# Layer 0's last queries ahead of the turned heads, the output products behind them, and h1 turned behind the products of values

## The chip, the core and the metric

The kernel runs on one core of one Trainium2 chip. The metric is the device time of one execution in microseconds; lower is better. The kernel before takes 1187.78 us (median of 3 runs, 1187.69 to 1188.09). The core's engines work from queues of their own, each in program order, and wait for each other by semaphores: TensorE (PE, matmuls), VectorE (DVE), ScalarE (ACT), GpSimd (POOL), and SyncE (SP), which issues the DMAs.

## The reference

Two layers of graph attention over 32 graphs of 256 nodes with 256 features, float32. Each layer normalises, applies a relu, attends under the graph's adjacency, projects, and adds the result to its input. Layer 0 has 8 heads of 64 and a second, affine layer norm inside; layer 1 has 4 heads of 64.

```python
def _L0_gnn_ref(x, graph_mask, gamma, beta, w_qkv, w_out, b_out):
    mu = jnp.mean(x, axis=-1, keepdims=True)
    var = jnp.mean(jnp.square(x - mu), axis=-1, keepdims=True)
    h = (x - mu) * jax.lax.rsqrt(var + LN_EPS) * gamma + beta
    q, k, v = jnp.split(h @ w_qkv.T, 3, axis=-1)
    ...
    scores = jnp.einsum('bihd,bjhd->bhij', q, k) * SCALE
    scores = jnp.where((graph_mask | eye)[:, None], scores, MIN_SCORE)
    out = jnp.einsum('bhij,bjhd->bihd', softmax(scores), v)
    return out.reshape(bsz, seq_len, INNER) @ w_out.T + b_out
...
h = jnp.maximum(_layernorm(x, axis=-1), 0.0)
x = x + _L0_gnn_ref(h, adj, ...)        # 8 heads
h = jnp.maximum(_layernorm(x, axis=-1), 0.0)
x = x + _L1_gnn_ref(h, adj, ...)        # 4 heads, no inner norm
```

## The kernel before

**Tiles.** A graph's 256 nodes are two tiles of 128 partitions (T = 2), its 256 features two chunks (K = 2). Products that need float32 accuracy are made of three matmuls of a high and a low part each (hi x hi, hi x lo, lo x hi). So each such operand passes from PSUM through ScalarE, which copies the high part, and VectorE, which subtracts it to make the low part.

**Turns and steps.** The program runs over turns n = -1 to 33. A turn has three steps S = 3n, 3n+1 and 3n+2, each of four heads: in steps 3n and 3n+1 the two halves of layer 0's heads of graph n, in step 3n+2 the four heads of layer 1 of graph n-1. A step's work is spread over the steps behind it: `score(S)` makes the scores (L757), VectorE's `take_scores` adds the mask and finds the maxima (L508) and their shifts (L502), ScalarE's `exps` exponentiates (L391), VectorE's `invert` takes reciprocals of the sums (L522), GpSimd's `normalize` multiplies (L303). One step later `turn_probs(S)` transposes the heads on TensorE (L774) and ScalarE copies them (L400); two steps later `attend(S)` multiplies by the values (L732), ScalarE's `attended_high` (L407) and VectorE's `attended_low` (L528) split the result.

**Jobs.** Between these stand the jobs, each in one of three PSUM banks that `JOBS` assigns, with the graph that a job works on as an offset: `qk0` 0 to 3 (layer 0's queries and keys, a pair of heads each; split by L421 and L591), `v0` 0 and 1 (values, L428), `out0` (layer 0's output products), `turn0` and `turn1` (transposes of the normalised rows h0 and h1, L854), `qk1` and `v1` (layer 1), `out1`. All other products are made at L782. A job's bank is free again when its reader has counted `job_drained`.

**The path from `out0`.** `out0` of graph n-1 runs in step 3n. VectorE adds its residual: x_mid (L615), finds its moments (L535, L539), GpSimd's `scale1` makes ln_scale (L310, L313), VectorE's `norm1_apply` makes h1 in two operations (L580). `turn1` transposes h1 in step 3n+1, ScalarE copies it with a relu (h1T_hi, L425), VectorE makes h1T_lo (L599), and `qk1` and `v1` use both.

**Order.** Every engine's order is written out by hand in the loop over n at the end of its block: nothing is scheduled at run time. An engine that waits holds up all that stands behind it in its own loop. On VectorE in step 3n that is: the scores, then inverts with `qk0` 2, `out0` (x_mid), the moments, the other inverts, `norm1_apply`, `make_mask1` (L647), and `qk0` 3 last. On GpSimd `scale1` stands between the normalisations of step 3n, and `add_bias0` (L340, x and the bias for graph n's x_mid) heads step 3n+1.

Of the kernel before, what the change touches and what calls it, by code (L numbers as in the profile page):

```python
# [20 lines left out]
def graph_attention(nc, x, adj, w0, wo0, w1, wo1, gamma, beta, bias0, bias1, out):  # L21
# [21 lines left out]

    def step_exists(S):
        n, u = divmod(S, STEPS)
        return exists(n) if u < 2 else exists(n - 1)

    def steps_before(S):
# [2 lines left out]


    JOBS = {
# [3 lines left out]
    }  # L57
    BANKS = 3
    SPLIT = ("qk0", "qk1", "turn0", "turn1")
# [33 lines left out]
    with ExitStack() as ctx:  # L93
# [191 lines left out]
        @block.gpsimd  # L285
        def _(pool):
            pool.memset(identity[:, :], 0.0).then_inc(cleared, 1)
            pool.memset(minus_half[:, :], -0.5).then_inc(cleared, 1)
            pool.memset(eps_tile[:, :], EPS).then_inc(cleared, 1)
            pool.memset(off_diagonal[:, :, :], MASKED).then_inc(cleared, 1)  # L290
            pool.wait_ge(cleared, 4)
            pool.affine_select(out=identity[:, :], in_=identity[:, :], compare_op=ALU.not_equal, fill=1.0,
                               base=0, pattern=[[-1, P]], channel_multiplier=1).then_inc(constants, 1)
            pool.affine_select(out=off_diagonal[:, :, :], in_=off_diagonal[:, :, :],
                               compare_op=ALU.not_equal, fill=0.0, base=0, pattern=[[P, T], [-1, N]],
                               channel_multiplier=1).then_inc(constants, 1)

            def normalize(S, h):
                if not step_exists(S):
                    return  # L300
                pool.wait_ge(inverse_written, HEADS * steps_before(S) + h + 1)
                head = probs[:, S % 2, h, :, :]
                pool.tensor_tensor(head, head, inverse[:, S % 2, h, :].unsqueeze(2).to_broadcast([P, T, N]),  # L303
                                   ALU.mult).then_inc(probs_written, 1)

            def scale1(g):
                if not exists(g):
                    return
                pool.wait_ge(mid_moments, g + 1)
                pool.tensor_tensor(eps_term[:, 2, :], moments[:, 2, :, 1], eps_tile[:, :], ALU.add)\  # L310
                    .then_inc(eps1_written, 1)
                pool.wait_ge(eps1_written, g + 1)
                pool.tensor_tensor(ln_scale[:, 1, :], eps_term[:, 2, :], minus_half[:, :],  # L313
                                   ALU.pow).then_inc(scale1_written, 1)

            def scale0(g):
                if not exists(g):
                    return
                pool.wait_ge(x_moments, g + 1)
                pool.tensor_tensor(eps_term[:, 0, :], moments[:, 0, :, 1], eps_tile[:, :], ALU.add)\  # L320
                    .then_inc(eps0_written, 1)
                pool.wait_ge(eps0_written, g + 1)
                pool.tensor_tensor(eps_term[:, 3, :], eps_term[:, 0, :], eps_tile[:, :], ALU.mult)\
                    .then_inc(eps_squared_written, 1)
                pool.wait_ge(eps_squared_written, g + 1)
                pool.wait_ge(relu_moments, g + 1)
                pool.tensor_tensor(eps_term[:, 1, :], eps_term[:, 3, :], moments[:, 1, :, 1],
                                   ALU.add).then_inc(var0_written, 1)
                pool.wait_ge(var0_written, g + 1)
                pool.tensor_tensor(ln_scale[:, 0, :], eps_term[:, 1, :], minus_half[:, :],  # L330
                                   ALU.pow).then_inc(scale0_written, 1)

            def add_bias0(n):
                if not exists(n):
                    return
                if n == 0:
                    pool.wait_ge(bias_loaded, 16 * 2)
                pool.wait_ge(x_again_loaded, 16 * (n + 1))
                wait_if(pool, job_drained[JOBS["out0", 0][0]], drained(n, ("out0", 0)) if n else 0)
                pool.tensor_tensor(residual0[:, :, :], x_again[:, :, :], bias0_rows[:, :, :],  # L340
                                   ALU.add).then_inc(residual0_written, 1)

            def add_bias1(n):
                if not exists(n - 1):
                    return
                pool.wait_ge(job_drained[JOBS["out0", 0][0]], drained(n, ("out0", 0)))
                if exists(n - 2):
                    pool.wait_ge(job_drained[JOBS["out1", 0][0]], drained(n, ("out1", 0)))
                pool.tensor_tensor(residual1[:, :, :], x_mid[:, :, :], bias1_rows[:, :, :],
                                   ALU.add).then_inc(residual1_written, 1)  # L350

            for n in range(FIRST_TURN, LAST_TURN + 1):
                S = STEPS * n
                normalize(S, 0)
                normalize(S, 1)
                scale1(n - 1)
                normalize(S, 2)
                normalize(S, 3)
                S = STEPS * n + 1
                add_bias0(n)  # L360
                normalize(S, 0)
                normalize(S, 1)
                scale0(n + 1)
                normalize(S, 2)
                normalize(S, 3)
                S = STEPS * n + 2
                normalize(S, 0)
                normalize(S, 1)
                add_bias1(n)
                normalize(S, 2)  # L370
                normalize(S, 3)

        @block.scalar
        def _(act):
# [58 lines left out]
            for n in range(FIRST_TURN, LAST_TURN + 1):  # L433
                S = STEPS * n
# [3 lines left out]
                exps(S, 0)  # L438
                job(n, ("qk0", 2))
                exps(S, 1)  # L440
                exps(S, 2)
                exps(S, 3)
                for h in range(HEADS):
                    copy_turned(S - 1, h)
                job(n, ("qk0", 3))
                S = STEPS * n + 1
                if n == 0:
                    weights_high(WO0_ALL)
                attended_high(S - 2)
                job(n, ("turn1", 0))  # L450
                exps(S, 0)
                job(n, ("v0", 0))
                exps(S, 1)
                job(n, ("v0", 1))
                for h in range(HEADS):
                    copy_turned(S - 1, h)
                job(n, ("qk1", 0))
# [3 lines left out]
                S = STEPS * n + 2  # L461
# [20 lines left out]
        def _(dve):  # L482
# [86 lines left out]
            def norm1_moments(n):  # L569
                if not exists(n - 1):  # L570
                    return
                dve.wait_ge(job_drained[JOBS["out0", 0][0]], drained(n, ("out0", 0)))
                find_moments(x_mid, 2, mid_stats, mid_moments, n - 1)
# [76 lines left out]
            for n in range(FIRST_TURN, LAST_TURN + 1):  # L650
                S = STEPS * n
# [2 lines left out]
                invert(S, 0)  # L654
                job(n, ("qk0", 2))
                invert(S, 1)
                job(n, ("out0", 0))
                norm1_moments(n)
                invert(S, 2)
                if n == 0:  # L660
                    weights_low(W0_V)
                invert(S, 3)
                norm1_apply(n - 1)
                make_mask1(n - 1)
                job(n, ("qk0", 3))
                S = STEPS * n + 1
                attended_low(S - 2)
                take_scores(S, (0, 1))
                job(n, ("turn1", 0))
                take_scores(S, (2, 3))  # L670
                invert(S, 0)
                norm0_x(n + 1)
                invert(S, 1)
                norm0_relu(n + 1)
# [5 lines left out]
                S = STEPS * n + 2  # L680
# [29 lines left out]
        def _(pe):  # L710
# [148 lines left out]
            for n in range(FIRST_TURN, LAST_TURN + 1):  # L859
                S = STEPS * n  # L860
                attend(S - 2)
                score(S)
                job(n, ("qk0", 2))
                job(n, ("out0", 0))
                turn_probs(S - 1)
                job(n, ("qk0", 3))
                S = STEPS * n + 1
                attend(S - 2)
                score(S)
                job(n, ("turn1", 0))  # L870
                job(n, ("v0", 0))
                job(n, ("v0", 1))
                turn_probs(S - 1)
                job(n, ("qk1", 0))
                job(n, ("qk1", 1))
                S = STEPS * n + 2
                attend(S - 2)
                score(S)
                job(n, ("turn0", 0))
                job(n, ("v1", 0))  # L880
                job(n, ("out1", 0))
                turn_probs(S - 1)
                job(n, ("qk0", 0))
                job(n, ("qk0", 1))
# [32 lines left out]
```

## Time and profile before

| | |
|---|---|
| median of 3 runs | 1187.78 us |
| the profiled execution | 1188.0 us |
| its span, first to last instruction | 1186.3 us |
| mean granted clock of TensorE | 0.993 of full |
| busy: PE, DVE, ACT, POOL | 94%, 80%, 69%, 47% |

The profile is one execution. Times are in us, unless marked ns; "L757" is a line of the kernel; "out<-in" names the tiles that an instruction writes and reads, with buffer numbers left out. Engines are PE (matmuls), PEld (its weight loads, which overlap PE), DVE, ACT, POOL and SP. In a timeline a bracket gives the engine's idle time ahead of an instruction and what ended it. A wait for several semaphores is put down to the one that came last. A turn of the middle of the program, n = 14, is used throughout.

### The profile page before, as it was taken

To read this page: it belongs to the slowest core of one execution; us is meant where nothing else is said; L and a number is where in the kernel's file an instruction comes from. 1 tells how busy PE (TensorE), PEld (TensorE's weight loads), DVE (VectorE), ACT (ScalarE), POOL (GpSimd) and SP (SyncE) were. 2 spreads that over 40 slices of the span, in tenths; PEclk is the share of its full clock that TensorE was granted. 3 is DMA by queue.
4 is the path that set the end of the run, shared out by engine and by line. 5 is a ranking of instruction groups with operands and counts; after the bars stand their busy time and mean duration, and the time that the engine had idled before them with its cause. 6 is when DMAs were issued, how large, how long until landed. Compare 5 with 4: busy or idle time off the path is not lost.

```text
span 1186.3 us, 28638 instructions
## 1 busy us (share of the span) xinstructions
PE 1116.4 (94%) x9856; PEld 981.0 (83%) x9856; DVE 954.4 (80%) x3464; ACT 818.3 (69%) x2377; POOL 558.0 (47%) x650
## 2 busy tenths in 40 slices
PE   4899999999999999999999999999999999999986
PEld 4778888988888988888988888988888988888975
DVE  6778888788888888888888888888888888888853
ACT  4567676867676867676867676767676767676763
POOL 3344445444545444545444545444545454545442
PEclk9889999999999999999999999999999999999999
DMA  5000011110011110011110011110011110111000
GB/s 158 21 23 14 22 32 32 30 33 12 25 32 33 30 33 11 26 32 32 30 32 9 27 33 33 31 33 7 29 32 33 30 33 5 32 33 33 19 12 19
DMA packets 47886, 34.87 MB, mean 29 GB/s; under 512 B 19584, under 2 KB 46976, under 8 KB 47744
## 3 DMA queue, kind: packets, MB, share of 16 engines
q1 hardware_dynamic: 47168, 32.52, 9.4%
q8 instruction: 81, 1.33, 0.5%
q10 hardware_dynamic: 576, 0.53, 0.1%
q14 instruction: 61, 0.50, 0.1%
HBM read 24.64 MB, written 8.39 MB: 28 GB/s over the span
## 4 chain that ended last, share of the span: by engine, by line
PE 77%; DVE 16%; POOL 3%; issue 2%; ACT 1%; DMA 0%; SPq 0%; POOLq 0%; DVEq 0%
PE jobs L782 43%; PE head L757 11%; PE attended L732 10%; PE head L774 9%; DVE h L580 6%; PE jobs L854 3%; DVE mask L647 3%; DVE stats L535 2%; DVE qk_lo L591 2%; POOL ln_scale L313 2%; DVE x_mid L615 2%; ACT probs L391 1%; DVE moments L539 1%; POOL eps_term L310 1%; DMA weights<-in_w 0%
## 5 line engine op out<-in xcount | busy, mean ns | idle before, releaser
L303 POOL TENSOR_TENSOR probs<-probs,inverse 128x512 f32<-128x512 f32 x384 | 403.2, 1064 | 558.4 <-DVE inverse L522 558.3
L391 ACT ACTIVATE probs<-probs,shift 128x256 f32<-128x256 f32 x768 | 381.2, 501 | 119.6 <-DVE shift L502 119.6
L508 DVE CUSTOM_DVE_ANT_0 probs<-head,mask 128x256 f32<-128x256 f32 x768 | 291.1, 417 | 0.0
L400 ACT ACTIVATE probsT<-head 128x512 f32<-128x512 f32 x384 | 195.4, 592 | 7.0 <-PE head L774 7.0
L774 PE MATMUL head<-identity,probs 128*128 128x128 f32 x1536 | 185.8, 274 | 3.3 <-POOL probs L303 2.8
L732 PE MATMUL attended<-probsT,values 128*64 128x256 f32 x1536 | 188.1, 387 | 0.7 <-ACT probsT L400 0.7
L774 PEld LDWEIGHTS head<-identity,probs 128*128 128x128 f32 x1536 | 172.6, 141 | 9.0 <-POOL probs L303 3.7
L757 PE MATMUL head<-qk_hi 64*128 64x256 f32 x768 | 122.5, 316 | 43.4 <-DVE qk_lo L591 43.0
L782 PE MATMUL jobs<-h0T_hi,weights_hi 128*128 128x256 f32 x512 | 153.1, 299 | 2.7 <-DVE h0T_lo L628 2.6
L732 PEld LDWEIGHTS attended<-probsT,values 128*64 128x64 f32 x1536 | 102.3, 137 | 56.1 <-issue 2.6
L391 ACT ACTIVATION_READ_ACCUMULATOR probs<-probs,shift 128x1 f32 x768 | 147.6, 192 | 0.0
L782 PE MATMUL jobs<-h0T_lo,weights_hi 128*128 128x256 f32 x512 | 144.6, 282 | 0.0
L782 PE MATMUL jobs<-h0T_hi,weights_lo 128*128 128x256 f32 x512 | 144.4, 282 | 0.0
L757 PEld LDWEIGHTS head<-qk_hi 64*128 64x128 f32 x768 | 72.7, 186 | 86.5 <-DVE qk_lo L591 49.9
L407 ACT ACTIVATE attn_hi<-attended 128x512 fp32r<-128x512 f32 x96 | 57.4, 598 | 85.4 <-PE attended L732 85.4
L782 PE MATMUL jobs<-weights_hi,attn_hi 128*128 128x256 f32 x384 | 108.2, 282 | 2.8 <-DVE attn_lo L528 2.8
L528 DVE TENSOR_TENSOR attn_lo<-attended,attn_hi 128x512 fp32r<-128x512 f32 x96 | 65.9, 686 | 54.8 <-ACT attn_hi L407 54.7
L757 PE MATMUL head<-qk_lo,qk_hi 64*128 64x256 f32 x768 | 108.8, 280 | 0.0
L782 PE MATMUL jobs<-weights_hi,attn_lo 128*128 128x256 f32 x384 | 108.4, 282 | 0.0
L782 PE MATMUL jobs<-weights_lo,attn_hi 128*128 128x256 f32 x384 | 108.3, 282 | 0.0
L757 PE MATMUL head<-qk_hi,qk_lo 64*128 64x256 f32 x768 | 108.3, 278 | 0.0
L782 PEld LDWEIGHTS jobs<-h0T_hi,weights_hi 128*128 128x128 f32 x512 | 97.6, 191 | 7.6 <-DVE weights_lo L486 3.0
(74 smaller groups left out, 2543.8 us busy)
## 6 DMA issues: line engine op xcount, KB each, us to landing
x_in<-in_x SPq DMA_DIRECT2D x32, 256.0 KB, 3.2
x_again<-in_x SPq DMA_DIRECT2D x32, 256.0 KB, 3.4
out_x<-y SPq DMA_DIRECT2D x32, 256.0 KB, 2.2
adj<-in_adj SPq DMA_DIRECT2D x64, 64.0 KB, 2.2
weights<-in_w SPq DMA_DIRECT2D x16, 64.0 KB, 2.8
weights<-in_w SPq DMA_DIRECT2D x1, 768.0 KB, 6.9
bias_rows<-in_bias ACTq DMA_DIRECT2D x2, 256.0 KB, 4.6
weights<-in_w SPq DMA_DIRECT2D x1, 512.0 KB, 4.9
```

Of the source, the lines that this page charges most:

```text
L303: pool.tensor_tensor(head, head, inverse[:, S % 2, h, :].unsqueeze(2).to_broadcast([P, T, N]), ALU.mult).then_inc(probs_written, 1)
L391: last = act.activation(head, head, ACT.Exp, bias=shift[:, S % 2, h, t:t + 1], scale=SCALE, accum_out=sums[:, S % 2, h, t:t + 1])
L400: act.activation(probsT[:, h, :, :], head_bank[h][:, :].rearrange("p (t n) -> p t n", t=T), ACT.Copy).then_inc(probsT_written, 1)
L407: act.activation(attention_output(S, attn0_hi, attn1_hi), attended[:, :].rearrange("p (q n) -> p q n", q=2), ACT.Copy).then_inc(attn_high, 1)
L508: last = dve.tensor_tensor_reduce(out=probs[:, k, h, t, :], in0=head_bank[h][:, t * N:(t + 1) * N], in1=mask[:, t, :], scale=1.0, scalar=L ...
L528: dve.tensor_tensor(attention_output(S, attn0_lo, attn1_lo), attended[:, :].rearrange("p (q n) -> p q n", q=2), attention_output(S, attn0_ ...
L580: last = dve.tensor_scalar(h1[:, t, :], x_mid[:, t, :], moments[:, 2, t, 0:1], ln_scale[:, 1, t:t + 1], ALU.subtract, ALU.mult)
L647: dve.tensor_scalar(mask1[:, :, :], adj1[:, :, :], -1.0, -MASKED, ALU.add, ALU.mult)\
L732: last = pe.matmul(attended[HEAD * e:HEAD * (e + 1), q * N:(q + 1) * N], v, probsT[:, 2 * q + e, t, :], start=(t == 0), stop=(t == T - 1))
L757: last = pe.matmul(head_bank[2 * q + e][:, t * N:(t + 1) * N], a[rows, t * P:(t + 1) * P], k[rows, N:2 * N], start=(c == 0), stop=(c == 2))
L774: last = pe.transpose(head_bank[h][:, c * N + t * P:c * N + (t + 1) * P], probs[:, S % 2, h, t, c * P:(c + 1) * P], identity[:, :])
L782: last = pe.matmul(out_ap, a(c), b(c), start=(c == 0 and m == 0), stop=(c == chunks - 1 and m == 2))
```

## The change

Only orders change, and with them the banks of `JOBS`; no instruction is added or removed. In step 3n the job `qk0` 3 moves forward to stand behind `qk0` 2 on TensorE, behind `exps` 1 on ScalarE and `invert` 1 on VectorE; `out0` moves behind `turn_probs` on TensorE, and with it x_mid and its moments behind `make_mask1` on VectorE. `norm1_apply` moves into step 3n+1, behind `attended_low`, and `scale1` on GpSimd behind the step's normalisations. In step 3n+1 `turn1` moves behind both `v0` jobs on TensorE and ScalarE, and behind the four heads' scores and the first invert on VectorE.

```diff
--- before.py
+++ after.py
@@ -51,9 +51,9 @@
 
 
     JOBS = {
-        ("qk0", 2): (1, 0), ("out0", 0): (2, -1), ("qk0", 3): (0, 0),
-        ("turn1", 0): (1, -1), ("v0", 0): (2, 0), ("v0", 1): (0, 0), ("qk1", 0): (1, -1), ("qk1", 1): (2, -1),
-        ("turn0", 0): (0, 1), ("v1", 0): (1, -1), ("out1", 0): (2, -2), ("qk0", 0): (0, 1), ("qk0", 1): (2, 1),
+        ("qk0", 2): (1, 0), ("qk0", 3): (0, 0), ("out0", 0): (2, -1),
+        ("v0", 0): (1, 0), ("v0", 1): (0, 0), ("turn1", 0): (2, -1), ("qk1", 0): (1, -1), ("qk1", 1): (0, -1),
+        ("turn0", 0): (2, 1), ("v1", 0): (1, -1), ("out1", 0): (0, -2), ("qk0", 0): (2, 1), ("qk0", 1): (0, 1),
     }
     BANKS = 3
     SPLIT = ("qk0", "qk1", "turn0", "turn1")
@@ -353,10 +353,10 @@
                 S = STEPS * n
                 normalize(S, 0)
                 normalize(S, 1)
-                scale1(n - 1)
                 normalize(S, 2)
                 normalize(S, 3)
                 S = STEPS * n + 1
+                scale1(n - 1)
                 add_bias0(n)
                 normalize(S, 0)
                 normalize(S, 1)
@@ -438,20 +438,20 @@
                 exps(S, 0)
                 job(n, ("qk0", 2))
                 exps(S, 1)
+                job(n, ("qk0", 3))
                 exps(S, 2)
                 exps(S, 3)
                 for h in range(HEADS):
                     copy_turned(S - 1, h)
-                job(n, ("qk0", 3))
                 S = STEPS * n + 1
                 if n == 0:
                     weights_high(WO0_ALL)
                 attended_high(S - 2)
-                job(n, ("turn1", 0))
                 exps(S, 0)
                 job(n, ("v0", 0))
                 exps(S, 1)
                 job(n, ("v0", 1))
+                job(n, ("turn1", 0))
                 for h in range(HEADS):
                     copy_turned(S - 1, h)
                 job(n, ("qk1", 0))
@@ -654,21 +654,21 @@
                 invert(S, 0)
                 job(n, ("qk0", 2))
                 invert(S, 1)
-                job(n, ("out0", 0))
-                norm1_moments(n)
+                job(n, ("qk0", 3))
                 invert(S, 2)
                 if n == 0:
                     weights_low(W0_V)
                 invert(S, 3)
-                norm1_apply(n - 1)
                 make_mask1(n - 1)
-                job(n, ("qk0", 3))
+                job(n, ("out0", 0))
+                norm1_moments(n)
                 S = STEPS * n + 1
                 attended_low(S - 2)
+                norm1_apply(n - 1)
                 take_scores(S, (0, 1))
-                job(n, ("turn1", 0))
                 take_scores(S, (2, 3))
                 invert(S, 0)
+                job(n, ("turn1", 0))
                 norm0_x(n + 1)
                 invert(S, 1)
                 norm0_relu(n + 1)
@@ -861,15 +861,15 @@
                 attend(S - 2)
                 score(S)
                 job(n, ("qk0", 2))
+                job(n, ("qk0", 3))
+                turn_probs(S - 1)
                 job(n, ("out0", 0))
-                turn_probs(S - 1)
-                job(n, ("qk0", 3))
                 S = STEPS * n + 1
                 attend(S - 2)
                 score(S)
-                job(n, ("turn1", 0))
                 job(n, ("v0", 0))
                 job(n, ("v0", 1))
+                job(n, ("turn1", 0))
                 turn_probs(S - 1)
                 job(n, ("qk1", 0))
                 job(n, ("qk1", 1))
```

## Rows read from the trace of the kernel before

**Rows 1.** The page: busy us, share and instructions; the granted clock in 40 slices.
```profile
PE 1116.4 (94%) x9856; PEld 981.0 (83%) x9856; DVE 954.4 (80%) x3464; ACT 818.3 (69%) x2377; POOL 558.0 (47%) x650
...
PEclk9889999999999999999999999999999999999999
```

**Rows 2.** Waits of PE: engine, line, releaser: us in total, times, longest.
```profile
PE head L757 <- DVE qk_lo L591: 43.0, 33, 4.8
```

**Rows 3.** The chain of waits, one turn: start, us, what.
```profile
519.37 0.70 DVE x_mid L615
...
521.48 0.71 POOL ln_scale L313
...
522.22 2.17 DVE h L580 x2
...
525.73 0.69 DVE qk_lo L591
```

**Rows 4.** Timeline of PE, the same turn: start, us, engine, line, operation.
```profile
519.04 0.29 PE L782 MATMUL jobs<-weights_hi,attn_lo 128*128 128x256 f32 x1
...
522.22 0.28 PE L782 MATMUL jobs<-h0T_hi,weights_lo 128*128 128x256 f32 x1
522.43 1.95 PE L732 MATMUL attended<-probsT,values 128*64 128x256 f32 x16
...
526.46 0.39 PE L757 MATMUL head<-qk_hi 64*128 64x256 f32 x2 [1.18 <-DVE qk_lo L591]
...
530.66 1.91 PE L774 MATMUL head<-identity,probs 128*128 128x128 f32 x16
532.33 0.36 PE L782 MATMUL jobs<-h1T_hi,weights_hi 128*128 128x256 f32 x1
```

**Rows 5.** Timeline of POOL, the same turn.
```profile
524.20 1.33 POOL L340 TENSOR_TENSOR residual<-x_again,bias_rows 128x512 f32<-128x512 f32 x1
```

**Rows 6.** Timeline of ACT, the same turn.
```profile
515.72 0.51 ACT L391 ACTIVATE probs<-probs,shift 128x256 f32<-128x256 f32 x1 [1.87 <-DVE shift L502]
...
524.42 0.60 ACT L407 ACTIVATE attn_hi<-attended 128x512 fp32r<-128x512 f32 x1 [1.29 <-PE attended L732]
528.06 0.60 ACT L425 ACTIVATE h1T_hi<-jobs 128x512 fp32r<-128x512 f32 x1 [3.04 <-PE jobs L854]
528.56 0.50 ACT L391 ACTIVATE probs<-probs,shift 128x256 f32<-128x256 f32 x1
...
531.49 2.05 ACT L400 ACTIVATE probsT<-head 128x512 f32<-128x512 f32 x4
```

**Rows 7.** Timeline of DVE, the same turn.
```profile
514.49 0.41 DVE L508 CUSTOM_DVE_ANT_0 probs<-head,mask 128x256 f32<-128x256 f32 x1
...
528.69 0.69 DVE L599 SCALAR_TENSOR_TENSOR h1T_lo<-jobs,h1T_hi 128x512 fp32r<-128x512 f32 x1
```

**Rows 8.** Single lines: count, duration ns min/median/max, first and last start, forms.
```profile
L580 DVE TENSOR_SCALAR h<-x_mid,moments,ln_scale x64: 406/1121/1129, 56.9 to 1159.8; 128x256 f32<-128x256 f32 x64
L647 DVE TENSOR_SCALAR mask<-adj x32: 419/1503/1509, 59.0 to 1160.1; 128x512 bf16<-128x512 uint8 x32
L340 POOL TENSOR_TENSOR residual<-x_again,bias_rows x32: 1277/1327/1332, 28.6 to 1129.8; 128x512 f32<-128x512 f32 x32
```

**Rows 9.** Timeline of DVE and PE in turn 32, near the program's end.
```profile
1161.60 0.69 DVE L599 SCALAR_TENSOR_TENSOR h1T_lo<-jobs,h1T_hi 128x512 fp32r<-128x512 f32 x1
...
1162.44 0.36 PE L782 MATMUL jobs<-h1T_hi,weights_hi 128*128 128x256 f32 x1 [1.50 <-DVE h1T_lo L599]
```

**Rows 10.** Timeline of PE and DVE in turns 0 and 1.
```profile
27.52 0.39 PE L757 MATMUL head<-qk_hi 64*128 64x256 f32 x2 [2.44 <-DVE qk_lo L591]
...
54.10 0.69 DVE L615 TENSOR_TENSOR x_mid<-jobs,residual 128x512 f32<-128x512 f32 x1 [0.89 <-PE jobs L782]
...
61.16 0.58 PE L757 MATMUL head<-qk_hi 64*128 64x256 f32 x2 [4.77 <-DVE qk_lo L591]
...
69.36 0.36 PE L782 MATMUL jobs<-h1T_hi,weights_hi 128*128 128x256 f32 x1
```

## The prediction

> **What bounds the kernel now.** I read the page first: TensorE is busy 94% of the span, and its granted clock is at nine tenths or more (2.4 GHz) in every slice but the second and the third [rows 1]. So only the matmuls' idle time can be won, and the question is where it lies. The list of waits answers: one wait stands out on TensorE, the scores' (L757) for a low part of layer 0's queries and keys (L591), 43.0 us in 33 waits, the longest 4.8 [rows 2]. The chain of waits tells why: in every turn it leaves TensorE at the end of the output products and runs through x_mid, the moments, GpSimd's ln_scale, the two operations that make h1 (2.17 us together), the mask, and only then the low part of qk0's fourth pair, which VectorE's program order puts behind all of them [rows 3]. In TensorE's timeline the second half of `score(3n+1)` starts with 1.18 us idle ahead of it [rows 4]. With the matmuls' refill that is a little over 1.2 us in each of some 30 steady turns. That is all this change can take away there, 3 to 4% at the very best.
>
> I count a turn from A, the start of `attend(3n-1)` (522.43), since what stands ahead of A waits for nothing on TensorE. From A to the first matmul of `qk1` (532.33) it is 9.90 us now [rows 4].
>
> **The change part by part.**
>
> *qk0's fourth pair in front.* TensorE makes it right behind the third; ScalarE copies it behind `exps(3n,1)`, VectorE subtracts behind `invert(3n,1)`, several us ahead of `score(3n+1)`. The 1.18 us wait goes. The matmuls are the same, so up to A TensorE's time is the same.
>
> *The output products behind the turned heads.* They now end where `attend(3n-1)` begins. x_mid starts 0.33 us behind their last matmul, and attend starts 0.21 us behind the last matmul ahead of it [rows 3, 4], so x_mid starts at A+0.12 (before: A-3.06). Everything that hangs on x_mid moves 3.2 us later against A. ln_scale begins 2.11 us behind x_mid and takes 0.71 [rows 3]: done at A+2.94.
>
> *GpSimd.* `scale1` stands behind the four normalisations of step 3n now, which are done by then, so it waits for the moments only. But what follows it at once is now `add_bias0`, whose inputs are long there, and it takes 1.33 us [rows 5]: A+2.9 to A+4.2 or 4.3.
>
> *VectorE ahead of the scores.* `attended_low(3n-1)` stands ahead of `norm1_apply` now. ScalarE's half starts at A+1.99, and VectorE follows 0.63 later [rows 6, 7] and takes 0.69, as the subtraction of the same shape in [rows 3]. So h1's two operations are issued at A+3.2 to A+3.3, while `add_bias0` runs. Alone one takes 0.41; in this trace it takes 1.12, because a GpSimd operation runs beside it, and the mask, 0.42 alone, takes 1.50 beside this very `add_bias0` (1.33) [rows 8]. In both cases VectorE's operation ends 0.1 to 0.3 us behind GpSimd's. I take it that h1's first operation ends so behind `add_bias0`, and that the second, with no GpSimd operation left to meet (the next one waits for an `invert` further down VectorE's queue), takes 0.41. VectorE then takes the scores of step 3n+1 from T = A+4.6. The bounds: A+3.9, if nothing is blocked, and A+5.4, if both operations are (2.17 us as now).
>
> The Trainium skill's page "SBUF — State Buffer", section "Who interferes with whom", says that the two engines share a pair of ports under an exclusive lock and that the second to issue blocks until the first has finished. Read strictly, h1's first operation would then run its whole 0.41 us behind `add_bias0`; T would be some 0.25 later and the time some 8 us longer. The rows above show only 0.1 to 0.3 us behind GpSimd's end, and by them I go.
>
> *The wait that the change adds.* `turn1` is now behind the values' products: on ScalarE its copy (h1T_hi) is queued behind `exps(3n+1,0)`, the first values' copy, `exps(3n+1,1)` and the second one, and on VectorE its low part behind all four heads' scores. `qk1` on TensorE needs that low part, and between `turn1` and `qk1` TensorE now has only the turned heads of step 3n instead of these and the values. From T: exps start 1.23 behind the first score operation [rows 6, 7]; the four ScalarE groups take 2.93 (528.56 to 531.49), the copy reaches VectorE after 0.63 (528.06 to 528.69) [rows 6, 7]; the first matmul of `qk1` comes 0.84 behind the start of that subtraction, as at the program's end [rows 9] (0.73 for the like hop from L591 to the scores [rows 3, 4]). Together 5.63: `qk1` starts at T+5.63 = A+10.23. TensorE could be there at about 9.90 - 1.18 - 0.2 = A+8.5. So a wait of 1.5 to 1.7 us stands where there was none, and A to `qk1` is 10.23 instead of 9.90: 0.33 us longer. In turns 2 to 31 that is 30 x 0.33 = +9.9 us. The turned heads in between may wait for scores being taken; they take 1.67 us (530.66 to 532.33 [rows 4]) and would have to start after A+8.5 to matter.
>
> *Behind `qk1`.* `norm0_x` and `norm0_relu` come behind the low part of h1T now, and `qk1`'s low parts behind them. The scores of step 3n+2 need these after both pairs of `qk1`, 24 matmuls like the 24 of two `qk0` pairs (1.5 us each, 522.22 - 519.04 - 1.67 [rows 4]), and after `attend(3n)`. That is over 3 us of cover for norm0's few operations, of which none waits for TensorE: I cost it at nothing, and where it is too short the excess would add to every turn. The mask is made earlier, and its next DMA on SP with it; nobody waits for it.
>
> *The ends.* Turn 0: the 2.44 us gap ahead of the second scores [rows 10] goes, but then the values' weights, whose low part VectorE makes behind `invert(0,2)`, are late; I take -1.5 (0 to -2.4). Turn 1: x_mid to `qk1` is 15.26 now (54.10 to 69.36 [rows 10]), with a 4.77 us gap and matmuls at half clock behind it. By the sum above it is 0.12 less than A to `qk1`, 10.1, with x_mid 1.5 later (the fourth pair of `qk0` stands ahead of it): 3.6 gained at most; I take -3 (-1 to -3.6). At the end the output products wait for the turned heads: +0.5 (0 to 1). Sum -4.0.
>
> *The sum.* +9.9 - 4.0 = +5.9 us. The profiled execution took 1188.0 with a span of 1186.3; the median of the runs is 1187.78, and 1187.8 + 5.9 = 1193.7.
>
> **The rivals.**
>
> 1. *Faster: h1 is not blocked.* If VectorE gets through beside `add_bias0`, T is A+3.9, `qk1` starts at A+9.5, 0.4 earlier than now: 30 x -0.4 - 4.0 = -16, 1172 us. It decides at T = A+4.27, where A to `qk1` is as now. For it: h1 took 0.41 where nothing ran beside it. Against it: 1.12 is the median of 64, and the mask is held up by the same GpSimd line [rows 8]. 15%.
> 2. *Half clock.* The new gap of 1.5 to 1.7 us could make the clock fall. A gap of 4.77 was followed by matmuls of 0.58 us for 0.39, and from those scores to `qk1` it took 8.20 us (61.16 to 69.36 [rows 10]) for 5.87 in a steady turn (526.46 to 532.33 [rows 4]): 2.3 us. In every turn that is +69, 1263 us. Against it: the 1.18 gap in every turn and one of 1.50 ahead of `qk1` at the end [rows 9] cost nothing. 6%.
> 3. *No change.* The wait moves and is as long as before, T lying near A+4.3: -4 from the ends alone, 1184 to 1190. Or the order doesn't free the scores, since qk0's fourth pair is late in another queue; I find none. 9%.
>
> **How the numbers follow.** Forecast 70%, rivals 15, 6 and 9. A measurement of this kernel tells apart about 0.2%, 2.4 us. The forecast's own bounds: the shorter hop (0.73) takes 3.3 off, T 0.1 earlier 3 more, the ends 2 more: 1185. A strict lock adds 8, the ends 2.5: 1204. The range of 1185 to 1204 holds the forecast and most of rival 3, and leaves rivals 1 and 2 out. Within the forecast about 60 in 70 lie over 1190.2. Slower: 60 + 6 = 66%. Same: 10 + 7 = 17%. Faster: 15 + 2 = 17%.
>
> **What would show it.** After the change the list of waits should have no wait of L757 for L591 in steady turns. In its place TensorE's L782 should wait for h1T_lo (L599), some 1.5 us in each of 30 turns. h1's first operation should take about 1 us, ending just behind `add_bias0`, the second 0.41; ScalarE's wait for turned h1 (L854) should vanish, since its copy is queued. The step from one A to the next should grow by some 0.3 us. I am wrong if the first scores of step 3n+1 are taken before A+4.3, if the clock falls, or if TensorE waits anywhere else.

## The result and the profile after

The changed kernel takes 1193.96 us (median of 4 runs, 1192.77 to 1194.41); the kernel before, with one run more, 1187.74 (1186.50 to 1188.09). The ratio is 1.006, with a 95% interval of 1.0048 to 1.0073: slower by 6.2 us, or 0.5 to 0.6%. The profiled execution took 1194.41, its span is 1192.7, 6.4 more than before.

The page of the changed kernel (busy us, share, instructions; the granted clock in 40 slices), to be set against [rows 1]:

```profile
PE 1117.7 (94%) x9856; PEld 981.1 (82%) x9856; DVE 921.3 (77%) x3464; ACT 815.2 (68%) x2377; POOL 562.0 (47%) x650
...
PEclk9999999999999999999999999999999999999998
```

Nothing there tells what happened: TensorE is as busy as before. VectorE has 33 us less of busy time. The mask (L647) has 31 us less: it takes 0.50 us in the median for the 1.50 of [rows 8]. It still meets GpSimd, but only the last 0.22 us of a normalisation (520.92 to 521.14) in place of nearly all of `add_bias0`. The operations of h1 (L580) have 23 us less, the like ones of `norm0` (L565) 16 more. The list of waits of the changed kernel (engine, line, releaser: us in total, times, longest) tells it:

```profile
PE jobs L782 <- DVE h1T_lo L599: 42.1, 31, 1.4
DVE h1T_lo L599 <- ACT h1T_hi L425: 41.4, 32, 1.5
...
PE head L757 <- DVE qk_lo L591: 1.0, 2, 0.5
```

The wait of [rows 2], 43.0 us in 33 waits, is down to 1.0 us. In its place stands one of nearly the same sum, 42.1 us in 31 waits: `qk1` waits for the low part of the turned h1. The timeline of TensorE in the changed kernel, same turn, shows it 1.36 us long (A, the start of `attend(3n-1)`, is 522.50 here):

```profile
522.29 0.28 PE L782 MATMUL jobs<-weights_hi,attn_lo 128*128 128x256 f32 x1
522.50 1.95 PE L732 MATMUL attended<-probsT,values 128*64 128x256 f32 x16
524.38 0.39 PE L757 MATMUL head<-qk_hi 64*128 64x256 f32 x2
...
525.20 0.28 PE L757 MATMUL head<-qk_hi 64*128 64x256 f32 x2
...
528.91 0.60 PE L854 MATMUL jobs<-identity,h 128*128 128x128 f32 x4
529.34 1.91 PE L774 MATMUL head<-identity,probs 128*128 128x128 f32 x16
532.61 0.38 PE L782 MATMUL jobs<-h1T_hi,weights_hi 128*128 128x256 f32 x1 [1.36 <-DVE h1T_lo L599]
```

Set this beside [rows 4]: the second half of the scores follows the first with no gap (525.20; there 1.18 us), the output products stand ahead of A, and `qk1` starts at A+10.11 where it was A+9.90. The chain of waits of the changed kernel, one turn (start, us, what), says which work lies in these 10.11 us; it runs through ScalarE's queue, as [rows 3] ran through VectorE's:

```profile
522.57 1.90 PE attended L732 x16
524.50 0.61 ACT attn_hi L407
525.13 0.37 DVE attn_lo L528
525.74 1.43 DVE h L580 x2
527.16 0.33 DVE probs L508
...
528.31 1.09 ACT probs L391 x4
529.40 0.16 ACT values L428
...
531.25 0.59 ACT h1T_hi L425
531.87 0.70 DVE h1T_lo L599
532.61 3.08 PE jobs L782 x24
```

Here is h1T_hi, whose input TensorE has transposed by about 529.5 (528.91 + 0.60 in the timeline): it is copied at 531.25, behind the exponentials and both values' copies, because that is its place in ScalarE's order.

**Where the 6.4 us lie.** From the start of `qk1` in turn 2 to its start in turn 31 the changed kernel takes 1039.05 us (102.63 to 1141.68), the kernel before 1033.16 (104.79 to 1137.95): +5.89, or 0.20 in each of 29 turns. The front, up to turn 2, gains 2.16. In the last turn with `qk1` (32) it starts 0.48 later behind the one ahead, and itself takes 2.23 longer. 5.89 - 2.16 + 0.48 + 2.23 = +6.44. This is one execution: another of the changed kernel took 1192.77 us, 1.6 less, at a mean granted clock of 0.996 for 0.993.

### The profile page after: what moved, and what is told of

Same layout as the page of the kernel before. It is cut to its first block, busy times and chain, and to the rows that moved or that the text cites. A ratio compares the mean times of both kernels' runs of the same rounds, so it can differ in the third digit from the quotient of the medians.

```text
span 1192.7 us, 28638 instructions
## 1 busy us (share of the span) xinstructions
PE 1117.7 (94%) x9856; PEld 981.1 (82%) x9856; DVE 921.3 (77%) x3464; ACT 815.2 (68%) x2377; POOL 562.0 (47%) x650
## 4 chain that ended last, share of the span: by engine, by line
PE 73%; DVE 12%; ACT 9%; issue 4%; POOL 1%; DMA 0%; SPq 0%; POOLq 0%; DVEq 0%
PE jobs L782 39%; PE attended L732 15%; PE head L774 9%; PE head L757 8%; ACT probs L391 5%; DVE h L580 4%; DVE probs L508 3%; DVE h1T_lo L599 2%; ACT attn_hi L407 2%; PE jobs L854 2%; ACT h1T_hi L425 2%; DVE attn_lo L528 1%; DVE shift L502 0%; DMA weights<-in_w 0%; ACT values L428 0%
## 5 line engine op out<-in xcount | busy, mean ns | idle before, releaser
L782 PE MATMUL jobs<-h0T_hi,weights_hi 128*128 128x256 f32 x512 | 150.4, 294 | 2.7 <-DVE h0T_lo L628 2.6
L782 PE MATMUL jobs<-h0T_lo,weights_hi 128*128 128x256 f32 x512 | 144.3, 282 | 0.0
L782 PE MATMUL jobs<-h0T_hi,weights_lo 128*128 128x256 f32 x512 | 144.3, 282 | 0.0
L757 PE MATMUL head<-qk_hi 64*128 64x256 f32 x768 | 119.0, 306 | 1.5 <-DVE qk_lo L591 1.0
L782 PE MATMUL jobs<-h1T_hi,weights_hi 128*128 128x256 f32 x256 | 76.9, 300 | 43.7 <-DVE h1T_lo L599 42.1
L782 PE MATMUL jobs<-weights_hi,attn_hi 128*128 128x256 f32 x384 | 110.7, 288 | 1.4 <-DVE attn_lo L528 1.4
L591 DVE TENSOR_TENSOR qk_lo<-jobs,qk_hi 128x512 fp32r<-128x512 f32 x128 | 87.9, 686 | 30.4 <-ACT qk_hi L421 30.4
L757 PE MATMUL head<-qk_lo,qk_hi 64*128 64x256 f32 x768 | 108.7, 279 | 0.0
L782 PE MATMUL jobs<-weights_hi,attn_lo 128*128 128x256 f32 x384 | 108.4, 282 | 0.0
L757 PE MATMUL head<-qk_hi,qk_lo 64*128 64x256 f32 x768 | 108.4, 278 | 0.0
L782 PE MATMUL jobs<-weights_lo,attn_hi 128*128 128x256 f32 x384 | 108.1, 281 | 0.0
```

What stands on the lines that cost most here:

```text
L591: dve.tensor_tensor(qk0_lo[:, p, :], jobs[b][:, :], qk0_hi[:, p, :].bitcast(F32), ALU.subtract).then_inc(job_drained[b], 1)
L757: last = pe.matmul(head_bank[2 * q + e][:, t * N:(t + 1) * N], a[rows, t * P:(t + 1) * P], k[rows, N:2 * N], start=(c == 0), stop=(c == 2))
L782: last = pe.matmul(out_ap, a(c), b(c), start=(c == 0 and m == 0), stop=(c == chunks - 1 and m == 2))
```

## The experiments

Theory: the removed wait (1.18 us and the refill) has been exchanged for a longer one, and the new one is set by two things, h1 held up by `add_bias0` on GpSimd, and the copy h1T_hi queued behind the exponentials and the values on ScalarE. Rivals: h1 is late for another reason than `add_bias0`; the copy's place doesn't matter, because TensorE or VectorE is late for `qk1` anyway; and the loss comes from one half of the change alone. Each edit below is to the changed kernel, except the fifth. The first four kernels share one comparison, in which the kernel before takes 1187.24, the last three another (1186.79).

### `add_bias0` behind the first normalisation

```diff
                 scale1(n - 1)
-                add_bias0(n)
                 normalize(S, 0)
+                add_bias0(n)
                 normalize(S, 1)
```

> Theory (h1's first operation is held up by add_bias0): with add_bias0 behind the first normalisation of step 3n+1 instead of ahead of it, both operations of L580 take 0.41 us, the first scores of step 3n+1 are taken at A+3.9 instead of A+4.58, and qk1 starts at A+9.4 instead of A+10.11. 30 turns x 0.69 = 21 us less than the changed kernel: 1173 us, below the kernel before. Rival (VectorE's operations are slow there for another reason, the queue or the moments): L580 keeps its 1.43 us a pair and the time stays at 1194.

Measured: 1171.09 us (1170.60 to 1171.39), ratio to the kernel before 0.9863 (0.9849 to 0.9878). The summary of line L580 in this kernel (count, duration in ns min/median/max, first and last start, form), to be set against [rows 8]:

```profile
L580 DVE TENSOR_SCALAR h<-x_mid,moments,ln_scale x64: 404/405/412, 59.7 to 1141.7; 128x256 f32<-128x256 f32 x64
```

Its timelines show VectorE's two operations of h1 and the next one, `add_bias0` on GpSimd, and `qk1` on TensorE (A is 512.94):

```profile
516.18 0.73 DVE L580 TENSOR_SCALAR h<-x_mid,moments,ln_scale 128x256 f32<-128x256 f32 x2
516.82 0.42 DVE L508 CUSTOM_DVE_ANT_0 probs<-head,mask 128x256 f32<-128x256 f32 x1
...
521.39 1.27 POOL L340 TENSOR_TENSOR residual<-x_again,bias_rows 128x512 f32<-128x512 f32 x1
...
522.35 0.38 PE L782 MATMUL jobs<-h1T_hi,weights_hi 128*128 128x256 f32 x1 [0.65 <-DVE h1T_lo L599]
```

With `add_bias0` out of the way no h1 operation takes over 0.412 us, the pair takes 0.73 instead of 1.43, the scores are taken from A+3.88 instead of A+4.58, and `qk1` starts at A+9.41 instead of A+10.11. All 0.70 us pass down the chain undiminished. So it is shown that `add_bias0` holds h1 up; and a wait of 0.65 is left, which is not its doing.

### The copy of turned h1 ahead of the second exponentials

```diff
                 exps(S, 0)
                 job(n, ("v0", 0))
+                job(n, ("turn1", 0))
                 exps(S, 1)
                 job(n, ("v0", 1))
-                job(n, ("turn1", 0))
```

This is in ScalarE's loop alone; TensorE and VectorE keep their order.

> Theory (the wait ahead of qk1 is ScalarE's queue: turned h1 stands behind the second exps and the second values' copy): with the copy h1T_hi directly behind the first values' copy it starts at A+7.3 instead of A+8.75, VectorE subtracts at A+8.0, where its own queue lets it, and qk1 starts at A+8.74. 30 x 1.37 = 41 us less than the changed kernel: about 1153 us. Rival (VectorE's queue, the four heads' scores ahead of the subtraction, is the bound): the wait ahead of qk1 shrinks by no more than a few tenths and the time stays above 1180.

Measured: 1151.51 us (1149.57 to 1151.63), ratio 0.9693 (0.9677 to 0.9710). From the timelines of ScalarE, VectorE and TensorE in this kernel (A is 504.18):

```profile
510.97 0.57 ACT L428 ACTIVATE values<-jobs 128x512 f32<-128x512 f32 x1
511.45 0.59 ACT L425 ACTIVATE h1T_hi<-jobs 128x512 fp32r<-128x512 f32 x1
...
512.16 0.67 DVE L599 SCALAR_TENSOR_TENSOR h1T_lo<-jobs,h1T_hi 128x512 fp32r<-128x512 f32 x1
...
512.88 0.38 PE L782 MATMUL jobs<-h1T_hi,weights_hi 128*128 128x256 f32 x1
```

h1T_hi comes at A+7.27 instead of A+8.75; `qk1` has no bracket, so no idle time that the view counts, and starts at A+8.70. The low part (512.16) now follows VectorE's own queue. Here h1 still meets `add_bias0` (the pair takes 1.42), and yet the kernel is 42 us faster than the changed one: of the two things, the place of one copy on ScalarE is the larger.

### Both

The edits of the two experiments above, together.

> Both edits. Theory: scores are taken at A+3.9, the copy of turned h1 starts as soon as turn1 is done (A+7.1), the subtraction at A+7.7, and qk1 at A+8.5, where TensorE's own order lets it: no wait is left between A and qk1, and the time is 48 us below the changed kernel, 1146 us. If a wait comes up elsewhere (the scores of step 3n+2 behind qk1's low parts, or h0T_lo ahead of qk0), up to 0.3 us in each turn come back: 1146 to 1155. Rival: no gain on top of the early copy alone, since the next limit is VectorE.

Measured: 1142.58 us (1142.02 to 1142.73), ratio 0.9623 (0.9608 to 0.9637), 3.4 us less than expected. TensorE's timeline of this kernel (A is 500.30):

```profile
506.70 0.60 PE L854 MATMUL jobs<-identity,h 128*128 128x128 f32 x4
...
508.80 0.36 PE L782 MATMUL jobs<-h1T_hi,weights_hi 128*128 128x256 f32 x1
```

`qk1` starts at A+8.50, which is where the prediction put TensorE by its own work. The 0.2 us between the second experiment's 8.70 and this were still a wait there, too short for the list: from turn 2 to turn 31 the two kernels differ by 6.8 us (998.65 and 991.84). Against the changed kernel the profiled execution is 52.4 us shorter (1192.7 and 1140.3). Of these, 47.2 lie in those 29 turns (1039.05 and 991.84), about as expected, and 5.2 ahead of them and behind; 1.5 of the 5.2 is `qk1` of turn 1, which takes 3.02 us here and took 4.53 in the changed kernel's execution, there at half clock for the most part. A turn lasts 34.20 us now, without a listed wait in it, and that is the measure for the others: before 35.63, changed 35.83, `add_bias0` later 35.12, copy early 34.43. By that measure the wait that the change removes is worth 1.43 us a turn, and the one that it makes 1.63. The gains of the first two experiments, 0.71 and 1.40, overlap. The banks of `JOBS` are those of the changed kernel here, and no wait is left in the steady turns, so the new banks cost nothing there.

### The first half alone: `turn1` ahead of the values again

```diff
                 attended_high(S - 2)
+                job(n, ("turn1", 0))
                 exps(S, 0)
                 job(n, ("v0", 0))
                 exps(S, 1)
                 job(n, ("v0", 1))
-                job(n, ("turn1", 0))
...
                 take_scores(S, (0, 1))
+                job(n, ("turn1", 0))
                 take_scores(S, (2, 3))
                 invert(S, 0)
-                job(n, ("turn1", 0))
...
                 score(S)
+                job(n, ("turn1", 0))
                 job(n, ("v0", 0))
                 job(n, ("v0", 1))
-                job(n, ("turn1", 0))
```

> The changed kernel with one part undone: turn1 again ahead of the products of values on TensorE and ScalarE, and between the two pairs of heads on VectorE. Theory: h1 is written at A+4.7, TensorE reaches turn1 at A+3.5 and waits 1.2 us for it (L854 for L580), and has no wait ahead of qk1, which starts at A+9.7: 30 x 0.39 = 12 us less than the changed kernel, 1182 us, and below the kernel before. So the part with the queries and the output products gains, and the part with turn1 costs. Rival (the order of step 3n is what costs): 1194 or more.

Measured: 1180.96 us (1180.25 to 1181.11), ratio 0.9946 (0.9931 to 0.9961). The largest of TensorE's waits in this kernel's list:

```profile
PE jobs L854 <- DVE h L580: 39.0, 32, 3.4
```

The same wait in TensorE's timeline, and `qk1` (A is 517.04):

```profile
521.73 0.66 PE L854 MATMUL jobs<-identity,h 128*128 128x128 f32 x4 [1.12 <-DVE h L580]
...
526.71 0.36 PE L782 MATMUL jobs<-h1T_hi,weights_hi 128*128 128x256 f32 x1
```

The wait is now for h1 itself, 1.12 us ahead of its transposes, a third wait in the place of the first; but nothing waits ahead of `qk1` (A+9.67). The turn lasts 35.40 us, so the queries and output products alone gain: 6.3 us to the kernel before of the same comparison (1187.24). Moving `turn1` as well turns that into a loss of 6.2.

### The second half alone: in the kernel before, only `turn1` behind the values

```diff
-        ("turn1", 0): (1, -1), ("v0", 0): (2, 0), ("v0", 1): (0, 0), ("qk1", 0): (1, -1), ("qk1", 1): (2, -1),
-        ("turn0", 0): (0, 1), ("v1", 0): (1, -1), ("out1", 0): (2, -2), ("qk0", 0): (0, 1), ("qk0", 1): (2, 1),
+        ("v0", 0): (1, 0), ("v0", 1): (0, 0), ("turn1", 0): (2, -1), ("qk1", 0): (1, -1), ("qk1", 1): (0, -1),
+        ("turn0", 0): (2, 1), ("v1", 0): (1, -1), ("out1", 0): (0, -2), ("qk0", 0): (2, 1), ("qk0", 1): (0, 1),
...
-                job(n, ("turn1", 0))
                 exps(S, 0)
                 job(n, ("v0", 0))
                 exps(S, 1)
                 job(n, ("v0", 1))
+                job(n, ("turn1", 0))
```

and the same on TensorE and VectorE, as in the change.

> The kernel before with one part of the change alone: turn1 behind the products of values, with the banks that the change gives. The wait of the scores for qk0's low part stays (1.18 us), so TensorE reaches qk1 at A+9.9. Theory: the scores are taken from A+4.50, turned h1 is copied behind exps, values, exps, values at A+8.66, and qk1 opens at A+10.03: a wait of only 0.1 us, 30 x 0.13 = 4 us slower than before, 1191 us. So the two waits are not to be added: the new one hides behind the old. Rival (the queue on ScalarE costs its 1.6 us whatever stands ahead): qk1 waits 1.4 us or more and the time is 1225 us or more.

Measured: 1191.79 us (1190.27 to 1192.27), ratio 1.0039 (1.0027 to 1.0052). The waits of TensorE in this kernel:

```profile
PE head L757 <- DVE qk_lo L591: 43.0, 33, 4.8
...
PE jobs L782 <- DVE h1T_lo L599: 1.4, 1, 1.4
```

And the low part of turned h1 and `qk1` from the timelines of VectorE and TensorE (A is 524.61):

```profile
533.89 0.69 DVE L599 SCALAR_TENSOR_TENSOR h1T_lo<-jobs,h1T_hi 128x512 fp32r<-128x512 f32 x1 [1.29 <-ACT h1T_hi L425]
...
534.64 0.39 PE L782 MATMUL jobs<-h1T_hi,weights_hi 128*128 128x256 f32 x1
```

The old wait stands as in [rows 2], to the tenth of a microsecond, and the new one hardly shows: TensorE, held up once ahead of the scores, comes to `qk1` so late that the low part, 0.75 us earlier, costs it only 0.13 us a turn (35.76 for 35.63). The two waits don't add: the first one hides the second. Removing it uncovers the second, and that is what the change does.

### The end as before

In turn 32 alone (G, the number of graphs, is 32), `out0` again ahead of the turned heads on TensorE and `norm1_apply` ahead of `attended_low` on VectorE:

```diff
...
-                turn_probs(S - 1)
-                job(n, ("out0", 0))
+                if n < G:
+                    turn_probs(S - 1)
+                    job(n, ("out0", 0))
+                else:
+                    job(n, ("out0", 0))
+                    turn_probs(S - 1)
```

The changed kernel's timeline of TensorE in turn 32:

```profile
1160.47 1.95 PE L732 MATMUL attended<-probsT,values 128*64 128x256 f32 x16
1164.48 0.75 PE L854 MATMUL jobs<-identity,h 128*128 128x128 f32 x4 [2.07 <-DVE h L580]
1166.65 0.58 PE L782 MATMUL jobs<-h1T_hi,weights_hi 128*128 128x256 f32 x1 [1.41 <-DVE h1T_lo L599]
```

And its window from 1165 to 1172 (length; busy us and instructions of PE, PEld, DVE, ACT and POOL; granted clock, DMA share, GB/s):

```profile
1165.00:1172.00 7.00, 5.59 (x28) 5.22 (x26) 1.39 (x2) 1.20 (x2) 0.00 (x0) 0.52 0.00 1
```

There are no scores and values in this turn to lie between the output products and h1's transposes, so TensorE waits twice, 2.07 and 1.41 us, with four transposes between. Behind that the granted clock is 0.52, close to the half level (1.2 GHz) all through, and `qk1` takes 5.30 us (1166.65 to 1171.95); in the kernel before, behind the 1.50 us of [rows 9], it takes 3.07 (1162.44 to 1165.51).

> The changed kernel with the order of before in the last turn but one (n = 32) alone, for the output products on TensorE and for h1 on VectorE. Theory: what the ends cost more than predicted is TensorE's clock there: the 2.07 us wait for h1 and the 1.41 us for its low part, one behind the other, are followed by qk1 at half clock (5.30 us instead of 3.07). With the old order the first wait is gone, qk1 is at full clock, and the time is 2.7 us less than the changed kernel: 1191.3 us. Rival (the end takes longer for another reason, such as the heads that wait for GpSimd there): no more than 0.5 us less.

Measured: 1190.80 us (1188.97 to 1192.42), ratio 1.0032 (1.0019 to 1.0044). `qk1` in this kernel's timeline of TensorE (its lines there are 4 further down):

```profile
1164.58 0.38 PE L786 MATMUL jobs<-h1T_hi,weights_hi 128*128 128x256 f32 x1 [1.41 <-DVE h1T_lo L599]
```

And the same window:

```profile
1165.00:1172.00 7.00, 6.57 (x63) 6.02 (x62) 4.33 (x20) 3.03 (x9) 0.00 (x0) 1.00 0.01 2
```

The wait of 2.07 is gone, that of 1.41 stands, the clock is full, and `qk1` takes 3.09 us. This kernel takes 4.0 us more than the kernel before of its own comparison, the changed kernel 6.2 more than that of its own: a gain of 2.2 us for 2.7 expected. (The medians alone differ by 3.2, but the kernel before was 0.95 us faster in this comparison, too.) The intervals of the two ratios don't overlap, so there is a gain; the runs of this kernel spread by 3.5 us, so its size is not known well, while the end's 2.2 us at half clock are read from the rows. The traces of the first four experiments, which leave the end as the change makes it, bear the clock out: behind the same gaps of 2.07 and 1.41 us their last `qk1` takes 4.43, 5.42, 4.56 and 4.35 us, and in the fifth, which has the 1.41 alone, 3.09.

### Both edits of the middle, and the end as before

> Both edits of the earlier kernel (bias later, copy early), and the old order in turn 32. Theory: 2.0 us less than with both edits alone (0.5 of waits and 1.6 of half clock ahead of the last scores): 1140.5 us. Rival: unchanged, 1142.6 us.

Measured: 1141.15 us (1140.70 to 1141.76), ratio 0.9616 (0.9602 to 0.9631). It is the lowest time of all, 3.8% below the kernel before. Against the same without the end, each taken from the kernel before of its own comparison, 1.0 us is left of the 2 expected (45.6 for 44.7 us), which is within the intervals of the two ratios and so not shown. The last `qk1` is at full clock in the trace, 3.09 us for 4.56.

## Why the prediction was right

The time (1193.7 predicted, 1193.96 measured) and its sign came out, and so did the mechanism, step by step: L757's wait for L591 gone, L782 waiting for L599 instead in each steady turn, ScalarE's idle wait for turned h1 gone, the first h1 operation held up and the second not. The sum came out by two errors of opposite sign, though (the steady turns 4.0 us below what was forecast, the ends 4.6 above), so that it came out to 0.3 us is luck. Two of the prediction's signs of being wrong did appear, at the ends alone: the clock fell there, and TensorE waits elsewhere too, for h1 itself (L854 for L580) 0.47 us in turn 1 and 2.07 in turn 32, and 0.6 for the values' weights in turn 0.

**A to `qk1`, held.** From A = 522.50, predicted and measured: x_mid A+0.12 and A+0.11; ln_scale done A+2.94 and A+2.93; h1 issued A+3.2 to 3.3 and A+3.24; T, the first scores taken, A+4.6 and A+4.58; `qk1` A+10.23 and A+10.11. The rows of GpSimd and VectorE in the changed kernel, with x_mid and the steps to T:

```profile
522.61 0.69 DVE L615 TENSOR_TENSOR x_mid<-jobs,residual 128x512 f32<-128x512 f32 x1 [1.19 <-PE jobs L782]
...
524.73 0.70 POOL L313 TENSOR_TENSOR ln_scale<-eps_term,minus_half 128x2 f32<-128x2 f32 x1
525.39 1.30 POOL L340 TENSOR_TENSOR residual<-x_again,bias_rows 128x512 f32<-128x512 f32 x1
...
525.74 1.43 DVE L580 TENSOR_SCALAR h<-x_mid,moments,ln_scale 128x256 f32<-128x256 f32 x2
527.08 0.41 DVE L508 CUSTOM_DVE_ANT_0 probs<-head,mask 128x256 f32<-128x256 f32 x1
```

`add_bias0` ends at 526.69. The first operation takes 1.10 us and ends at 526.84, 0.15 behind it; the second takes 0.40. The Trainium skill's page "SBUF — State Buffer", section "Who interferes with whom", says, for VectorE instructions that use the pair of ports shared with GpSimd, that the one that issues first gets the pair for the whole instruction and the other fully blocks. That VectorE is held up, the first experiment's 0.73 for 1.43 bears out. That the blocked operation then still runs whole behind the other's end, as a strict reading has it, does not show here: by an estimate from these rows (the end of `add_bias0` at A+4.19, and the 0.64 from h1's start to the scores in the first experiment) T would be about A+4.83. The profile's spans on GpSimd are rough, so the 0.25 us between the two is no more exact than they are.

**The hop into `qk1`, mis-sized.** From the start of the low part to the first matmul the sum took 0.84 from the program's end [rows 9]; it is 0.74 in the steady turn (531.87 to 532.61), like the other hop of [rows 3, 4] (0.73). That is nearly all of the difference between 10.23 and 10.11. So a turn grew by 0.20, not 0.33, and 29 turns by 5.9 us, not 30 by 9.9. The row from another stage was taken over the like row from the same stage; the shorter value stood in the range only.

**The ends, mis-sized.** -4.0 predicted; +0.55 measured (-2.16 + 0.48 + 2.23).
- Turn 0 gains 0.55 us for 1.5: `qk0`'s first pair behind it starts at 42.45 for 43.00. The values come 1.2 us earlier, and TensorE then waits longer for h0 ([3.53 <-DVE h L565] for 2.57). A wait behind the removed one was not looked for there.
- Turn 1 gains what was said: `qk1` starts 3.9 us earlier, at 65.45 for 69.36, 4.5 predicted of turns 0 and 1 together, so 3.4 for 3 in turn 1 itself. But it starts behind 1.58 us idle and then runs at half clock for most of its length, 4.53 us to its end (69.98) for 2.98, which gives 1.55 back. This half clock comes and goes: in the execution of the sixth experiment the gap is 1.59 and `qk1` takes 3.01, and in that of the first 1.58 and 3.02.
- The end: the 0.48 was predicted (0.5). The 2.23 at half clock was not.

The first matmul of `qk1` in turn 1, in the changed kernel and in the sixth experiment:

```profile
65.45 0.36 PE L782 MATMUL jobs<-h1T_hi,weights_hi 128*128 128x256 f32 x1 [1.58 <-issue]
...
65.52 0.36 PE L786 MATMUL jobs<-h1T_hi,weights_hi 128*128 128x256 f32 x1 [1.59 <-issue]
```

**The rivals.** Rival 1, h1 not blocked, did not occur, but its condition can be made: with `add_bias0` later, T was A+3.88 (3.9 in the rival), `qk1` A+9.41 (9.5), and the time 1171.09 (1172). So its price and its place came out, and only the condition failed. Rival 2, the half clock, did not occur in the steady turns (the new gap of 1.36 was costed at 1.5 to 1.7, and the clock stays at 1.00 there), but it did at the two ends of this execution; the rival had it in every turn or nowhere. The [rows 9] gap of 1.50, which was evidence against it, was followed by full clock, but there no gap of 2.07 stood ahead of it as at the changed kernel's end. Rival 3, no change, came closest of the rivals: a turn is 0.20 us longer than before. T decided it, as the rival said: with the 5.53 us measured from T to `qk1`, A to `qk1` would have been as before at T = A+4.37, and T was A+4.58.

**`norm0` behind `qk1`, at nothing.** It held: from `qk1` to the next A it is 25.69 us in the kernel before (532.33 to 558.02) and 25.72 in the changed one (532.61 to 558.33). VectorE's h of `norm0` (L565) takes 0.67 us on average for 0.42, one of its two operations running beside a normalisation now, and costs TensorE nothing.

## What to carry to other kernels

When a wait on the bounding engine is removed, first look for the wait that it hid: add up the chain to the next thing that the engine needs, and compare it with the time at which the engine will now be there. A move on one engine moves a step behind other work on every other engine that the step passes through; here the transposes were well placed on TensorE, while their copy was left behind the second exponentials and a values' copy on ScalarE, though TensorE needed it sooner than those. Moving that one copy two places, and one GpSimd addition one place, turned the loss of 0.5 to 0.6% into a gain of 3.8%.

## What the runs showed of the hardware

- Short gaps on TensorE are not alike. One of 1.36 us in every turn of 35.83 left the granted clock at full. Two of 2.07 and 1.41 with four transposes between them were followed by a granted clock of 0.52, which cost 2.2 us on 24 matmuls; in all five kernels with these two gaps that `qk1` took 4.35 to 5.42 us, and behind the 1.41 alone, in three kernels, 3.1. A gap of 1.58 in turn 1 was followed by half clock in one execution, and gaps of 1.58 and 1.59 in two others were not.
- A GpSimd addition of 1.30 us beside VectorE's h1 made a pair of 0.73 us take 1.43; where the addition stood one place further down, none of 64 such operations took over 0.412.
- In these rows the cost of such a meeting went with how much of GpSimd's operation was still to run. The mask, 0.42 us alone, took 1.50 when it started 0.10 behind the start of `add_bias0`, and 0.50 when it started 0.22 ahead of the end of a normalisation; both times it ended 0.28 us behind GpSimd's operation. The normalisation that GpSimd started under it took 1.22 us for 1.04.
